# Mamba stage: a decay bank lent from the projections around Silu, and front work, GpSimd products and sum copies in other slots

### Which function is being tuned?

```python
xz = jnp.einsum('bld,ed->ble', x, in_proj_w)
xc, z = jnp.split(xz, 2, axis=-1)
xp = jnp.pad(xc, ((0, 0), (K - 1, 0), (0, 0)))
xc = sum((xp[:, k:k + Ls, :] * conv_w[:, k] for k in range(K))) + conv_b
xc = jax.nn.silu(xc)
x_dbl = jnp.einsum('bld,ed->ble', xc, x_proj_w)      # dt, Bm, Cm
dt = jax.nn.softplus(jnp.einsum('blr,dr->bld', dt, dt_proj_w) + dt_proj_b)
dA = jnp.exp(dt[..., None] * A)
dBx = dt[..., None] * Bm[:, :, None, :] * xc[..., None]
# step over l: h = dA_t * h + dBx_t; y = sum_s h * C_t
y = ys.transpose(1, 0, 2) + xc * Dp
y = y * jax.nn.silu(z)
return jnp.einsum('bld,ed->ble', y, out_proj_w)
```

### Which lines change?

A fourth place for decays is lent: decay 31 (`LENT`, the last in front of the Silus) goes into the `ps_p` bank of the last z, once ACT has emptied it; PE's next but one fill (`behind_lent`) waits for scan 31 before it writes there. The other 63 decays use the three own banks in turn (`OWN`). The Silus move from slot 16 to 14. POOL's products move from slots 5, 7, 9, 11, 13, 15, 17, 28 to 3, 5, 7, 9, 15, 17, 19, 28. Most fills and their copies move by one to three slots, z0 and z1 to slots 1 and 4, the gates and `back` of the second half one slot sooner. `y_take` moves from slots 20 and 4 to 18 and 3. The z copies wait for the gates by halves, and `back_free` also waits for the hand-on in front of its own.

```diff
-    C_ON_POOL = (5, 7, 9, 11, 13, 15, 17, 28)
+    C_ON_POOL = (3, 5, 7, 9, 15, 17, 19, 28)
...
-    PE_CONV, PE_Z, PE_OUT, PE_XP = ((0, 1), (3, 4), (8, 9), (12, 13)), (10, 11, 13, 14), ((15, 16), (17, 18)), (19, 20)
-    PE_DT, PE_X = (21, 21, 22, 22), (27, 28, 29, 30)
-    ACT_CONV, ACT_Z, ACT_OUT, ACT_XP = (5, 5, 10, 14), (11, 12, 14, 15), (17, 19), 21
-    ACT_DT, ACT_X = (22, 22, 23, 23), (28, 29, 30, 31)
-    SILU_AT, PART2_AT, SOFT_AT = 16, 23, (23, 24)
-    TAKE_AT, PE_BACK, GATE_AT, FREE_AT = (20, 4), ((23, 24), (6, 7)), ((25, 26), (7, 8)), ((26, 27), (8, 9))
+    PE_CONV, PE_Z, PE_OUT, PE_XP = ((0, 1), (2, 3), (7, 8), (9, 10)), (1, 4, 11, 12), ((13, 14), (16, 17)), (18, 19)
+    PE_DT, PE_X = (21, 21, 22, 22), (26, 27, 28, 29)
+    ACT_CONV, ACT_Z, ACT_OUT, ACT_XP = (2, 4, 9, 11), (3, 5, 12, 13), (16, 18), 20
+    ACT_DT, ACT_X = (22, 22, 23, 23), (27, 28, 29, 30)
+    SILU_AT, PART2_AT, SOFT_AT = 14, 23, (23, 24)
+    TAKE_AT, PE_BACK, GATE_AT, FREE_AT = (18, 3), ((23, 24), (5, 6)), ((25, 26), (6, 7)), ((25, 26), (6, 7))
...
+    LENT = 2 * (SILU_AT + 1) + 1
...
-    def exp_bank(e):
-        return 1 if e == 2 * SLOTS - 1 else e % 3
+    OWN = [e for e in range(2 * SLOTS) if e != LENT]
...
     def exp_after(e):
-        earlier = [p for p in range(e) if exp_bank(p) == exp_bank(e)]
-        return earlier[-1] if earlier else [p for p in range(2 * SLOTS) if exp_bank(p) == exp_bank(e)][-1] - 2 * SLOTS
+        i = OWN.index(e)
+        return OWN[i - 3] if i >= 3 else OWN[i - 3] - 2 * SLOTS
...
+    def decay(s, q, e):
+
+        if e == LENT and q < SLOTS:
+            return bank(s, "z", K - 1)
+        return ps_da[:, OWN.index(e) % 3, :]
+
+    def behind_lent(s, *name):
+        return s.scanning and s.middle and s.table[name] == s.table[("z", K - 1)] + 2
...
                     pe.wait_ge(p_free, ONE + use(s, *name) + 1)
+                    if behind_lent(s, *name):
+                        pe.wait_ge(scanned, ONE + s.k * SLOTS * 2 + LENT + 1 + 4)
...
-                if e == 0 and s.tail:
-                    act.wait_ge(gated, ONE + s.k * 4)
+                if e % HK == 0 and s.tail:
+                    act.wait_ge(gated, ONE + s.k * 4 - (HK if e == 0 else 0))
...
-                    act.wait_ge(scanned, ONE + k * SLOTS * 2 + exp_after(e) + 1 + 4)
+                    if e == LENT:
+                        act.wait_ge(p_free, taken(s, "z", K - 1))
+                    else:
+                        act.wait_ge(scanned, ONE + k * SLOTS * 2 + exp_after(e) + 1 + 4)
...
-            def back_free(k, h, kk):
+            def back_free(s, k, h, kk):
                 act.wait_ge(gated, ONE + k * 4 + h * HK + kk + 1)
+                act.wait_ge(p_free, taken(s, f"back{h}", kk) - 1)
                 act.sem_inc(p_free, 1)
```

More of the change, by code:

```diff
@@ L1322, in decays @@
                     e = 2 * r + kk
-                    act.wait_ge(scanned, ONE + k * SLOTS * 2 + exp_after(e) + 1 + 4)
+                    if e == LENT:
+                        act.wait_ge(p_free, taken(s, "z", K - 1))
+                    else:
+                        act.wait_ge(scanned, ONE + k * SLOTS * 2 + exp_after(e) + 1 + 4)
                     blk = HK * (r // S) + kk
-                    act.activation(ps_da[:, exp_bank(e), :], dt[:, j, blk, :], ACT.Exp,
+                    act.activation(decay(s, q, e), dt[:, j, blk, :], ACT.Exp,
                                    scale=amat[:, j, blk, r % S:r % S + 1]).then_inc(da_ready, 1)
@@ L1367, in step @@
                     if s.tail and q in FREE_AT[1]:
-                        back_free(s.k - 1, 1, FREE_AT[1].index(q))
+                        back_free(s, s.k - 1, 1, FREE_AT[1].index(q))
                     if q in FREE_AT[0]:
-                        back_free(s.k, 0, FREE_AT[0].index(q))
+                        back_free(s, s.k, 0, FREE_AT[0].index(q))
                     for e in range(K):
@@ L1422, in end @@
                 y_take(s.nj, s.k - 1, 1)
-                back_free(s.k - 1, 1, 0)
-                back_free(s.k - 1, 1, 1)
+                back_free(s, s.k - 1, 1, 0)
+                back_free(s, s.k - 1, 1, 1)
                 out_copy(s, 0)
@@ L1529, in scans @@
                     dve.wait_ge(da_ready, ONE + s.k * SLOTS * 2 + e + 1)
-                    h, a = hh[:, q % RING, kk, :], ps_da[:, exp_bank(e), :]
+                    h, a = hh[:, q % RING, kk, :], decay(s, q, e)
                     if s.j:
```

### Where does the old version spend its time?

One profiled execution on the slowest core, in us unless ns is written; L12 is line 12 of the kernel. 1 busy time (PEld: TensorE's weight loads), 2 busy tenths in 40 slices (PEclk: granted clock), 3 DMA queues, 4 the chain that ended last, 5 costly groups with the idle time before them and its releaser, 6 DMA issues. The chain is left out here.

```text
span 8239.9 us, 165558 instructions
## 1 busy us (share of the span) xinstructions
PE 6896.3 (84%) x55909; PEld 5023.9 (61%) x56132; DVE 6020.3 (73%) x8278; ACT 4647.3 (56%) x7795; POOL 5813.9 (71%) x4008
## 2 busy tenths in 40 slices
PE   8799999999999985788878887788887785866993
PEld 6677777777777762455545555555554554545882
DVE  4477777777777764999999999999999997640116
ACT  2377767767777753666666666666666663211223
POOL 0188878878888852999999999999999995322005
PEclk9899999999999986998989989898999987878995
DMA  3301011010010024221122211122111211332213
GB/s 104 103 0 26 0 26 26 0 26 14 12 26 0 6 73 143 69 71 62 58 67 70 72 62 59 67 70 71 62 59 67 70 69 60 130 143 84 66 56 126
DMA packets 175718, 489.50 MB, mean 59 GB/s; under 512 B 31894, under 2 KB 70452, under 8 KB 154160
## 3 DMA queue, kind: packets, MB, share of 16 engines
q1 hardware_dynamic: 158256, 442.45, 16.5%
q10 hardware_dynamic: 10880, 25.28, 0.8%
q0 software_dynamic: 6144, 16.33, 0.6%
HBM read 360.72 MB, written 123.73 MB: 59 GB/s over the span
## 5 line engine op out<-in xcount | busy, mean ns | idle before, releaser
L1533 DVE TENSOR_TENSOR_SCAN hh<-mb_ps_da,state,hh 128x512 f32<-128x512 f32 x2048 | 2491.9, 1267 | 166.2 <-ACT mb_ps_da L1325 97.4
L1456 POOL TENSOR_TENSOR hh<-dtx,bb 128x1024 f32<-128x1024 f32 x1024 | 2405.5, 2370 | 290.2 <-PE mb_ps_y L1164 282.5
L652 POOL TENSOR_TENSOR p_lo<-p_turned 128x512 bf16<-128x512 f32 x2048 | 2088.6, 1041 | 522.9 <-ACT p_turned L618 270.6
L1325 ACT ACTIVATE mb_ps_da<-dt,amat 128x512 f32<-128x512 f32 x2048 | 1391.3, 686 | 1148.3 <-DVE hh L1533 1140.2
L545 PE MATMUL ps_s<-k_head,q_tile 64*128 64x512 f32 x4096 | 1379.7, 642 | 59.7 <-POOL q_tile L663 45.0
L1164 PEld LDWEIGHTS mb_ps_y<-ident,hh 128*128 128x128 f32 x8192 | 1046.2, 153 | 586.3 <-issue 332.2
L1164 PE MATMUL mb_ps_y<-ident,hh 128*128 128x128 f32 x8192 | 1178.2, 293 | 268.5 <-ACT dt L1339 118.8
L671 DVE TENSOR_SCALAR_CACHE_REDUCE prob<-ps_s 128x1024 f32<-128x1024 f32 x1024 | 1248.7, 1220 | 99.2 <-PE ps_s L545 92.8
L611 ACT ACTIVATE prob<-prob,nmx 128x1024 f32<-128x1024 f32 x1024 | 1169.4, 1142 | 28.2 <-DVE nmx L676 28.2
L618 ACT ACTIVATE p_turned<-ps_t 128x512 f32<-128x512 f32 x1280 | 737.1, 597 | 769.2 <-PE ps_t L558 769.2
L558 PEld LDWEIGHTS ps_t<-ident,prob 64*128 64x128 f32 x16384 | 909.4, 139 | 356.2 <-issue 317.1
(11 more groups left out here) (226 smaller groups left out, 7908.8 us busy)
## 6 DMA issues: line engine op xcount, KB each, us to landing
bb<-mb_bc SPq DMA_DIRECT2D x128, 1024.0 KB, 4.7
cc<-mb_bc SPq DMA_DIRECT2D x256, 256.0 KB, 3.1
q_head<-q_full SPq DMA_DIRECT2D x16, 1024.0 KB, 16.6
mb_u<-u SPq DMA_DIRECT2D x32, 512.0 KB, 3.3
m_dirs<-dtx SPq DMA_DIRECT2D x32, 512.0 KB, 8.3
ex_w<-in_L_ffn_w SPq DMA_DIRECT2D x16, 1024.0 KB, 7.6
xbuf<-ml_zero SPq DMA_DIRECT2D x16, 640.0 KB, 5.6
ex_xr<-xbuf SPq DMA_DIRECT2D x40, 256.0 KB, 2.8
```

Of the source, the lines that this page charges most:

```text
L652: pool.tensor_tensor(lo[:, k, ms, :], pt[:, k, ms, :], hi_view[:, k, ms, 1::2], ALU.subtract).then_inc(lo_ready, 1)
L1325: act.activation(ps_da[:, exp_bank(e), :], dt[:, j, blk, :], ACT.Exp, scale=amat[:, j, blk, r % S:r % S + 1]).then_inc(da_ready, 1)
L1456: pool.tensor_tensor(hh[:, r % RING], dtx[:, j, half(r // S)], bb[:, r % S, :].unsqueeze(1).broadcast_to([P, HK, CH]), ALU.mult).then_inc( ...
L1533: dve.tensor_tensor_scan(h, a, h, state[:, s.j, q % S, blk:blk + 1], ALU.mult, ALU.add).then_inc(scanned, 1)
```

### What were the times without the change?

| | us |
|---|---|
| median of three executions | 8241.36 (8236.83 to 8242.0) |
| the profiled execution, its time | 8241.67 |
| its span, first to last instruction | 8239.9 |
| DVE busy, POOL busy, PE busy, ACT busy | 6020.3, 5813.9, 6896.3, 4647.3 |
| granted TensorE clock, mean | 0.914 |

### Did it help?

New time over old: 0.9828, so faster.

The changed kernel takes 8097.77 us (median of four runs, 8094.1 to 8104.82), the kernel before in the same comparison 8240.56. The ratio is 0.9828 with a 95% interval of 0.9811 to 0.9845. The profiled execution took 8096.61 us (span 8094.9) against 8241.67 before: 145.1 us less. Forecast were 8122 and 120 us less.

What follows compares the result with a forecast made beforehand. DVE was taken as the bound, through its own work and four kinds of wait. Terms -2.4 - 0.95 - 1.05 - 0.2 + 0.8 = -3.8 us a step, over 31.5 steps -120: 8241.7 to 8122 us, range 8045 to 8205.

Steps and rivals of the forecast that it cites:

- Silu and lent bank: Silus two slots sooner, decay 31 in a lent bank: DVE's wait behind them 3.09 to 0.67, -2.4 us a step.
- Rival (b): Silu's gain given back at the next late spread or ACT's crowded slots 22 to 24: -1.3 a step, 8200, chance 0.15.
- Rival (a): PE stays at full clock and the spreads all come in time: -6 us a step, 8050, chance 0.14.
- (d): The Silu doesn't start sooner because z3's copy or the conv copies come late: 8240, chance 0.05.
- the rule that spoke against the change: ACT's table switches: by the page's drain the Silu wait would be 0.67 + 2.76 us, the gain nearly nil.
- Products 19 and 20: Product 19 leaves DVE for POOL, and the wait for its late spread goes: -0.95 us a step.
- my walk: Slot-by-slot tracing of a step: y copy free at 60.7 when the sums are ready, so PE doesn't stand there.
- Products 8 and 12: PE and ACT front work in other slots, no two 1.73 us fills in slots 7 to 19: 1.05 us gained, bounds 0 and 1.25.
- The new wait: At spread 0, late because conv 0 runs at half clock after PE idles: +0.8 us a step, bounds 0 and 3.5.
- Edge and product 30: ACT's x copies and halo end sooner, so the save behind the loop's edge is there for product 30: 0.2 gained.
- Products 21 and 22: PE still idles for ACT's dt copies ahead of spread 21, so they keep 2.5 + 0.3 us of wait.
- The reserve of POOL: POOL reaches input part 8 of the next step some 2 us before its release, so it stays covered.

Runs made afterwards that it cites:

- after: The changed kernel itself, as in the diff, against the kernel before: 8097.77 us, ratio 0.9828.
- pool_old: The changed kernel with POOL's products in their old slots 5, 7, 9, 11, 13, 15, 17, 28: 8182.27 us, ratio 0.9924.
- xp_twice: The changed kernel with PE's x_proj matmuls done twice in slots 18 to 20, to keep PE busy ahead of dt: 8131.10 us, ratio 0.9863.
- dt23_soft24_p21: The changed kernel with dt fills 2 and 3 in slot 23, softplus one slot later, and product 21 on POOL instead of 17: 8088.95 us, ratio 0.9814.
- free_late: The changed kernel with the second half's gate banks handed on in slots 8 and 9 instead of 6 and 7: 8241.35 us, ratio 0.9997.
- x_old: The changed kernel with x fills and copies one slot later, as before the change: 8112.68 us, ratio 0.9838.
- take_old: The changed kernel with `y_take` at slots 20 and 4 again: 8114.67 us, ratio 0.9863.
- the best kernel: The changed kernel with dt fills 2 and 3 in slot 23, and softplus, first-half back, gates, hand-on and x one slot later: 8028.99 us, ratio 0.9741.

### Why the prediction came out as it did

**Silu and lent bank: right, in mechanism and size.** Forecast 0.67 behind the Silus, measured 0.62, in every step 0.61 to 0.68. The two causes in the sum were tried apart: without the lent bank 2.02, without products 11 and 13 on DVE 2.86. Rival (b), that the gain is given back at products 21 to 24, is ruled out in after itself: the wait at 21 stayed at 2.55 while the beat fell by 4.73. Rival (a) falls with the granted clock of 0.50 in slots 21 to 24, (d) with the Silus, which do start sooner. As for the rule that spoke against the change, the Trainium skill (ScalarE: Activation LUTs, What ACT_TABLE_LOAD costs) has some 1380 ns of drain at each switch. The rows above show the next ACTIVATE 0.02 us behind the load, and none of that drain.

**Products 19 and 20: the step that failed.** I let 0.95 go with product 19 and put nothing at product 20. Product 20 waits 0.84. These are two waits with two causes. In the kernel before, spread 19 was queued behind PE's stand of 3.34 us for ACT's copy of the sums and behind the sums themselves (the row at 5042.84). Spread 19 on PE and product 19 on DVE, in the kernel before:

```profile
5046.28 0.38 PE L1151 MATMUL mb_ps_c<-xbc,pick 128*128 128x512 bf16 x1
```
```profile
5046.69 1.22 DVE L1540 TENSOR_TENSOR hh<-hh,mb_ps_c 128x1024 f32<-128x1024 f32 x1 [1.16 <-PE mb_ps_c L1151]
```

With `y_take` at slot 18 PE no longer stands for that copy, and pool_old has product 19 on DVE without any wait. So the 0.95 wasn't product 19's to take along. It goes with the sooner copy, as far as these rows tell; no run moved the copy back with product 19 on DVE. The wait at product 20 is new, and there my walk was wrong: it had PE standing for nothing once the copy was free. PE stands some 2.2 us for POOL's product 17 and 0.7 for the x_proj copy, drops to half clock, and spread 20 is late. In xp_twice and dt23_soft24_p21 PE doesn't stand for product 17, and there the wait at product 20 is gone.

**Products 8 and 12: right, slightly short.** 1.25 measured where I took 1.05. The 0.2 that I held back for spread 11 didn't arise. That this gain hangs on the earlier hand-on of the gate banks stood nowhere in my sum, and free_late shows it: 139 us with the one constant, now at product 6. What took the wait at product 12 away wasn't tried apart.

**The new wait: a term mis-sized.** Conv 0 ran at half clock as forecast. Timelines of PE and DVE in after, around a step's start:

```profile
4471.94 3.63 PE L1123 MATMUL mb_ps_p<-xpre,cwd 128*128 128x512 f32 x4
```
```profile
4481.23 1.22 DVE L1555 TENSOR_TENSOR hh<-hh,mb_ps_c 128x1024 f32<-128x1024 f32 x1 [0.24 <-PE mb_ps_c L1162]
```

Four matmuls take 3.63 us, against 1.98 at full clock. But spread 0 comes 0.24 late here, and in time in most steps, where I had 0.9: in these rows the clock is back for the sum behind conv 0 (row 4475.41 of PE takes 1.04). All new waits are 0.2 a step, not 0.8. With x a slot later (x_old) they stay the same, so that the place of x, which I held to be the cause, doesn't decide it.

**Edge and product 30:** 0.57 gained, not 0.2. x_old gives back 0.26 of it at the edge. The wait at product 30, which I had put down to the sooner x, stays away in x_old, so that cause was wrong. What took it away wasn't tried apart.

**Products 21 and 22: the number right, the way to it only in part.** 2.77 before, 2.60 after. My walk had PE idle 2.5 and 2.8 us ahead of spread 21, on ACT's copies. The rows have 2.15 for POOL's product 17, 0.84 for the x_proj copy and 0.34 for a dt copy, and then work at half clock: two fills and two sums in 3.26, 1.97, 3.78 and 1.97 us, 4.8 more than at full clock (1.98 and 1.09). That the wait comes out where it was is in part luck. `y_take` at slot 18 does remove PE's stand of 3.34, and product 21 gains nothing by it, as argued. What I had not seen is that with the sooner copy none of the four runs falls into the slow rhythm of take_old.

**Sum.** Forecast -2.4 - 0.95 - 1.05 - 0.2 + 0.8 = -3.8. Measured -2.47 - 0.11 - 1.25 - 0.57 + 0.2 - 0.17 = -4.37, with the beat at -4.73. Products 19 and 20 were 0.84 too good; the new wait (0.6), the edge (0.37), products 8 and 12 (0.2) and products 21 and 22 (0.17) were too bad. The errors partly cancel, so that the total is nearer than its parts are by luck. The reserve of POOL was right: it stands 2.55 us for input part 8 where I had some 2.

Its row in the timeline of POOL in after:

```profile
4489.05 2.37 POOL L1471 TENSOR_TENSOR hh<-dtx,bb 128x1024 f32<-128x1024 f32 x1 [2.55 <-PE mb_ps_y L1175]
```

This row of after's POOL timeline answers to the earlier trace rows. With a beat of 107.48 in the best kernel and some 105 of work on both DVE and POOL, little more than 2 us a step is left to be had by placing.

### What carries over to other kernels?

Price a stall in an in-order queue by what makes the engine late, not by the consumer at which it shows. Product 19's wait was that of a copy which another part of the change moved, product 20's came from a stand that no part of the sum had walked, and a product less in front of a late spread only made DVE wait longer (dt23_soft24_p21). Where two causes end at the same place (here PE's spread 22 and ACT's save) only removing both pays. When work is moved to an earlier slot, list everything that hands it its buffer, since one hand-on left behind cost the whole gain. A long fixed piece on one engine is best hidden by giving the engine that waits something else to do beside it and one buffer more to do it from.

### What did the runs show of the hardware?

- One execution can change its rhythm: take_old at 112.4 us a step for nine steps and soon after at 109.2, with the same instructions. Its granted clock was 0.927 over the whole, after's 0.917. PE's stands of 4.50 and 4.54 us had the same work behind them. The granted clock was 0.50 for 15 us from 3893 on in the one step, and 0.51 for 3 us and then 0.92 in the other. The cause stays open.
- A gap of 2.15 us and one of 0.84 with a sum between them were followed by three 3 us stretches at 0.50 with PE busy, and one at 0.56. In the earlier trace rows, 0.53 was followed by 1.00 in the next stretch. At 0.50, dt fills took 3.26 to 3.78 us instead of 1.98. The two gaps are 3.0 us, and the two fills and two sums behind them took 4.8 more than at full clock: there the gaps cost PE more in what followed than in themselves.
- More work on PE didn't buy more time at full clock where it counted: xp_twice did all of x_proj twice and was slower than after by 0.0035, 29 us.
